# A software-pipelined transformer-like block in a loop over 16 images: the loop's turn moved inside the tile stage, one group mean issued a product earlier, and the copying of image borders spread over eleven slots

## What was changed

The loop has one turn fewer and its body is rotated: it begins inside the tile stage. TensorE and ScalarE turn before slot 10 of the 35, VectorE before slot 15. What came before is written out ahead of the loop, the remainder behind it. TensorE runs one of the seven whitening products ahead of the group mean instead of two. The 16 column copies are issued four a slot in slots 13 to 16, and the two row copies are cut by tile row into 14, two a slot in slots 18 to 24.

```diff
+COLUMNS_AT, ROWS_AT = 13, 18
...
+PE_TURN, ACT_TURN, DVE_TURN = 10, 10, 15
...
+    def rebase(self, i):
+        self.base = i * self.per
...
-        cp_col, cp_img = sig("columns_copied", 2 * TY * 16), sig("rows_copied", 2 * 16)
+        cp_col, cp_img = sig("columns_copied", 2 * TY * 16), sig("rows_copied", 2 * (TY - 1) * 16)
...
-            def image_rows(n):
+            def image_rows(n, bands):
                 sp.wait_ge(cp_col.sem, cp_col.at(n))
-                sp.dma_start(img[TX:PT, 0:2, :, :], img[0:PT - TX, TR:TR + 2, :, :]).then_inc(cp_img.sem, 16)
-                sp.dma_start(img[0:PT - TX, 2 + TR:, :, :], img[TX:PT, 2:4, :, :]).then_inc(cp_img.sem, 16)
+                for ty in bands:
+                    upper, lower = slice(ty * TX, (ty + 1) * TX), slice((ty + 1) * TX, (ty + 2) * TX)
+                    sp.dma_start(img[lower, 0:2, :, :], img[upper, TR:TR + 2, :, :]).then_inc(cp_img.sem, 16)
+                    sp.dma_start(img[upper, 2 + TR:, :, :], img[lower, 2:4, :, :]).then_inc(cp_img.sem, 16)
...
-                        if s == XP_AT + TWO + 1:
-                            image_columns(n)
-                        if s == XP_AT + TWO + 3:
-                            image_rows(n)
+                        if COLUMNS_AT <= s < COLUMNS_AT + TY // 2:
+                            image_columns(n, range(2 * (s - COLUMNS_AT), 2 * (s - COLUMNS_AT) + 2))
+                        if ROWS_AT <= s < ROWS_AT + TY - 1:
+                            image_rows(n, (s - ROWS_AT,))
...
                 if n is not None:
-                    whiten(n, (0, 1))
+                    whiten(n, (0,))
                 group_mean(i, 1, 7)
                 if n is not None:
-                    whiten(n, (2, 3, 4))
+                    whiten(n, (1, 2, 3, 4))
...
-            sample_tiles(0, None)
+            first_tiles(0, None)
             last_tiles(0, None)
             far_sample(0)
-            with pe.Fori(0, N - 1) as i:
-                windows(i, i + 1)
-                sample_tiles(i + 1, i)
+            windows(0, 1)
+            first_tiles(1, 0)
+            with pe.Fori(0, N - 2) as i:
                 last_tiles(i + 1, i)
                 far_sample(i + 1)
+                windows(i + 1, i + 2)
+                first_tiles(i + 2, i + 1)
+            last_tiles(N - 1, N - 2)
+            far_sample(N - 1)
             windows(N - 1, None)
             rest(N - 1)
...
+            windows(0, 1)
+            slots(1, 0, range(0, DVE_TURN))
+            with dve.Fori(0, N - 2) as i:
+                ownm.rebase(i + 1)
+                owne.rebase(i)
+                slots(i + 1, i, range(DVE_TURN, TR * SHIFTS))
                 far_sample(i + 1)
+                windows(i + 1, i + 2)
+                slots(i + 2, i + 1, range(0, DVE_TURN))
```

More of the change, by code:

```diff
@@ L428, in load_x, with image_columns @@
                 sp.dma_start(y1, a["x"][bass.ds(n, 1)].rearrange("a c n -> c (a n)")).then_inc(x_in.sem, 16)
-            def image_columns(n):
+            def image_columns(n, bands):
                 sp.wait_ge(xp_s.sem, xp_s.at(n))
-                for ty in range(TY):
+                for ty in bands:
                     p0 = ty * TX
@@ L531, in _ @@
             load_x(0)
-            image_columns(0)
-            image_rows(0)
+            image_columns(0, range(TY))
+            image_rows(0, range(TY - 1))
             next_x(1)
@@ L1002, in project_windows, with first_tiles @@
                 mm.then_inc(y2_p.sem, 1)
-            def sample_tiles(n, i):
+            def first_tiles(n, i):
                 pe.wait_ge(o_s.sem, o_s.at(n, 0))
                 project(n, 1, 0)
[L1007 to L1028, removed]
@@ new lines, in first_tiles, with slots @@
+                slots(n, i, range(0, PE_TURN))
+            def slots(n, i, which):
+                for s in which:
+                    c, dy = s // SHIFTS, s % SHIFTS
+                    if dy == 0 and c + 1 < TR:
+                        project(n, c + 1, 1)
+                    if s < TR * SHIFTS - 1:
+                        sum_taps(n, c, dy)
+                    if i is not None and 2 * s != CONV_Q[-1]:
+                        after_windows(i, 2 * s)
+                    if dy == 0 and c:
+                        turn_sum(n, c - 1)
+                    elif dy == 1:
+                        if c + 1 == TR:
+                            pe.wait_ge(nf_d.sem, nf_d.at(n))
+                            nc.tensor.transpose(ps[0:1, 7, 0:PT], near[0:PT, NEAR:NEAR + 1], ident[0:PT, 0:PT]
+                                                ).then_inc(nf_p.sem, 1)
+                        if c:
+                            project_out(n, c - 1)
+                    elif dy == 4 and c + 2 < TR:
+                        project(n, c + 2, 0)
+                    if i is not None and 2 * s + 1 != CONV_Q[-1]:
+                        after_windows(i, 2 * s + 1)
@@ L1030, in last_tiles @@
             def last_tiles(n, i):
+                slots(n, i, range(PE_TURN, TR * SHIFTS))
                 k = CHUNKS - 1
@@ L1340, in aggregated, with first_tiles, slots, last_tiles @@
                                      ).then_inc(ag_s.sem, 1)
-            def sample_tiles(n, i):
+            def first_tiles(n, i):
                 copy_offsets(n, 1, 0)
-                for c in range(TR):
+                slots(n, i, range(0, ACT_TURN))
+            def slots(n, i, which):
+                for s in which:
+                    c, dy = s // SHIFTS, s % SHIFTS
                     ahead = c + 1 < TR
[L1346 to L1367, removed]
+                    if c and dy == 0:
+                        taps_sum(n, c - 1)
+                    elif c and dy == 1:
+                        turned_sum(n, c - 1)
+                    elif c and dy == 2:
+                        sampled(n, c - 1)
+                    if ahead and dy == 0:
+                        copy_offsets(n, c + 1, 1)
+                    elif ahead and dy == 2:
+                        exp_mask(n, c + 1)
+                    if i is not None:
+                        after_windows(i, 2 * s)
+                    if ahead and 0 < dy < 3:
+                        hats(n, c + 1, dy - 1)
+                    elif c + 2 < TR and dy == 4:
+                        copy_offsets(n, c + 2, 0)
+                    if i is not None:
+                        after_windows(i, 2 * s + 1)
+            def last_tiles(n, i):
+                slots(n, i, range(ACT_TURN, TR * SHIFTS))
                 taps_sum(n, TR - 1)
@@ L1393, in _ @@
                 before_last(s, 0)
-            sample_tiles(0, None)
-            last_tiles(0)
+            first_tiles(0, None)
+            last_tiles(0, None)
             far_sample(0)
[L1397 to L1400, removed]
-                far_sample(i + 1)
+            windows(0, 1)
+            first_tiles(1, 0)
+            with act.Fori(0, N - 2) as i:
+                own.rebase(i + 1)
+                last_tiles(i + 1, i)
+                far_sample(i + 1)
+                windows(i + 1, i + 2)
+                first_tiles(i + 2, i + 1)
+            own.rebase(N - 1)
+            last_tiles(N - 1, N - 2)
+            far_sample(N - 1)
             own.end()
@@ new lines, in slots @@
+                    if s == 0:
+                        dve.wait_ge(cp_img.sem, cp_img.at(n))
+                        alone(dve)
+                    multiply(n, c, dy)
+                    if dy == 0:
+                        by_row(n, c, 1 if c else 2)
+                    elif c and dy == 1:
+                        by_row(n, c, 2)
+                    if ahead and dy == 3:
+                        sum_mask(n, c + 1)
+                        norm_mask(n, c + 1)
+                    if i is not None:
+                        after_windows(i, 2 * s)
@@ new lines, in slots @@
+                    if ahead and dy == 1:
+                        shift_mask(n, c + 1)
+                    if c and dy == 3:
+                        sampled_stats(ownm, n, c - 1)
+                    if not ahead and dy == 0:
+                        V.tensor_reduce(near[0:PT, NEAR:NEAR + 1], near[0:PT, 0:NEAR], AX.X, ALU.add).then_inc(nf_d.sem, 1)
+                    if not ahead and dy == 4:
+                        dve.wait_ge(nf_p.sem, nf_p.at(n))
+                        far_flag(n)
+                    if i is not None:
+                        after_windows(i, 2 * s + 1)
@@ L2019, in rest @@
+                    if ahead and dy == 4:
+                        rows_by_mask(n, c + 1)
+                        by_row(n, c + 1, 0)
             def rest(i):
@@ L2032, in _ @@
                 before_last(s, 0)
-            sample_tiles(0, None)
+            slots(0, None, range(0, TR * SHIFTS))
             far_sample(0)
-            with dve.Fori(0, N - 1) as i:
-                windows(i, i + 1)
-                sample_tiles(i + 1, i)
-                far_sample(i + 1)
+            windows(0, 1)
+            slots(1, 0, range(0, DVE_TURN))
```

(8 more changed lines are left out.)

## What the kernel has to compute

```python
x = x + _L0_conv_ref(_gn(x), ...)   # whitening by power iterations on the covariance
x = x + _L1_conv_ref(_gn(x), ...)   # deformable 3x3 convolution (DCNv3)
x = x + _L2_conv_ref(_gn(x), ...)   # attention in 7x7 windows, then between windows
x = x + _L3_conv_ref(_gn(x), ...)   # masked 3x3 convolution

# _L1: the sampling, for each of 16 groups and 9 points
xproj = inp @ in_w + in_b
...
offset = x1 @ off_w + off_b
mask = softmax((x1 @ mask_w + mask_b).reshape(N, H, W, G, P), -1)
samp = (v00 * (1 - wx) + v01 * wx) * (1 - wy) + (v10 * (1 - wx) + v11 * wx) * wy
out = einsum('hwpc,hwp->hwc', samp, m)
out = out @ out_w + out_b

# _L2: inside each window of 49 pixels and a token, 16 heads
dots = einsum('bhid,bhjd->bhij', q * scale, k)
out = einsum('bhij,bhjd->bhid', softmax(dots), v)
...                                  # then attention between the 64 windows, and w_out

# _gn: 32 groups of 4 channels
return ((g - mean(g)) / sqrt(var(g) + eps)).reshape(v.shape)
```

## The kernel as it stood

| what | before |
|---|---|
| measured, median of 3 | 9387.29 us |
| profiled execution, its own time | 9381.39 us |
| span of the profile | 9379.5 us |
| PE busy | 7921.2 us (84%) |
| DVE busy | 7347.3 us (78%) |
| ACT busy | 4158.8 us (44%) |
| share of the span in the chain that ended last | PE 60%, DVE 23%, issue 11%, ACT 5% |
| DVE idle before line 1850 (attention's result into its buffer) until a transfer of windows_out is done, whole run | 12.1 us in 12 waits |

### Profiler output for the unedited kernel

How to read it: one execution, slowest core, us unless ns; L and a number is a source line. 1 busy time by engine, 2 the same in 40 slices (tenths; PEclk the granted TensorE clock), 3 DMA queues, 4 the chain that set the end, 5 groups by cost and what they waited for, 6 DMA issues and landing times.

```text
span 9379.5 us, 289665 instructions
## 1 busy us (share of the span) xinstructions
PE 7921.2 (84%) x123582; PEld 4467.3 (48%) x123582; DVE 7347.3 (78%) x9217; ACT 4158.8 (44%) x7020; POOL 191.4 (2%) x253
## 2 busy tenths in 40 slices
PE   6457898888988898898889889898988989898897
PEld 6324545454454545444454544445454444545454
DVE  2478887978887887888788788888978888897873
ACT  0034545444454545445454544545454454545432
POOL 0000000000000000000000000000000000000000
PEclk7579999999999999999999999999998999999998
DMA  5000111111021111102011110201111020111101
GB/s 121 0 20 17 50 37 45 42 44 48 26 56 31 51 33 46 46 27 59 28 51 33 47 46 28 60 27 50 33 48 45 29 60 27 49 33 49 45 26 56
DMA packets 231851, 391.62 MB, mean 42 GB/s; under 512 B 26736, under 2 KB 168016, under 8 KB 223312
## 3 DMA queue, kind: packets, MB, share of 16 engines
q1 hardware_dynamic: 230544, 372.67, 14.2%
HBM read 190.38 MB, written 130.55 MB: 34 GB/s over the span
## 4 chain that ended last, share of the span: by engine, by line
PE 60%; DVE 23%; issue 11%; ACT 5%; DVEq 1%; DMA 0%; SPq 0%; POOL 0%; ACTq 0%; POOLq 0%
PE ps L900 11%; PE ps L699 9%; PE ps L765 7%; DVE arena L1737 4%; PE ps L1001 4%; PE ps L798 4%; PE ps L991 3%; PE ps L814 3%; DVE arena L1792 3%; PE ps L773 3%; PE ps L787 2%; PE ps L721 2%; DVE arena L1715 2%; DVE arena L1720 2%; DVE arena L1832 2%
## 5 line engine op out<-in xcount | busy, mean ns | idle before, releaser
L900 PE MATMUL ps<-arena,ident 64*64 64x512 f32 x5600 | 1661.1, 645 | 320.7 <-DVE arena L1737 320.7
L902 PE MATMUL ps<-arena,ident 48*64 48x512 f32 x5600 | 1664.3, 646 | 0.0
L1737 DVE TENSOR_TENSOR arena<-arena 112x2560 f32<-112x2560 f32 x560 | 1577.9, 2819 | 15.7 <-PE ps L902 9.7
L900 PEld LDWEIGHTS ps<-arena,ident 64*64 64x64 f32 x5600 | 463.6, 141 | 1288.8 <-issue 1279.1
L765 PE MATMUL ps<-arena,wqk 128*128 128x400 f32 x2048 | 879.8, 546 | 150.3 <-DVE arena L1841 108.8
L699 PE MATMUL ps<-vp,convw 128*128 128x448 f32 x2016 | 832.3, 551 | 19.2 <-ACT vp L1327 19.2
L814 PE MATMUL ps<-arena 64*64 64x33 f32 x32768 | 635.1, 225 | 118.8 <-issue 76.2
L1243 ACT ACTIVATE arena<-ps 112x864 f32<-112x864 f32 x224 | 199.4, 890 | 1137.4 <-PE ps L721 1132.7
L1720 DVE TENSOR_TENSOR arena<-arena 112x576 f32<-112x576 f32 x896 | 679.3, 758 | 31.0
L1826 DVE COPY arena<-ps 128x400 f32<-128x400 f32 x512 | 292.8, 572 | 520.8 <-PE ps L765 520.4
L1832 DVE TENSOR_REDUCE arena<-ps 128x16 f32<-128x800 f32 x512 | 505.0, 986 | 242.1 <-PE ps L787 238.1
(11 more groups left out here) (301 smaller groups left out, 12773.2 us busy)
## 6 DMA issues: line engine op xcount, KB each, us to landing
windows_out<-arena SPq DMA_DIRECT2D x1024, 100.0 KB
arena<-windows_out SPq DMA_DIRECT2D x224, 256.0 KB, 3.9
arena<-windows_out SPq DMA_DIRECT2D x224, 192.0 KB, 3.3
arena<-in_wqk SPq DMA_DIRECT2D x16, 2048.0 KB, 8.0
arena<-in_x_t SPq DMA_DIRECT2D x16, 1568.0 KB, 11.0
arena<-in_x SPq DMA_DIRECT2D x16, 1568.0 KB, 7.3
arena<-arena SPq DMA_DIRECT2D x32, 784.0 KB
out_x<-xb SPq DMA_DIRECT2D x112, 224.0 KB, 2.0
```

The source lines that it names most:

```text
L900: nc.tensor.matmul(ps[half, 3, :], ident[0:SLOT, 0:SLOT], prod[0:SLOT, ring(c, dy), dx, :], start=(s < 2), stop=(s >= TAPS - 2), skip_grou ...
L902: mm = nc.tensor.matmul(ps[half, 4, :], ident[SLOT:PT, SLOT:], prod[SLOT:PT, ring(c, dy), dx, :], start=(s < 2), stop=(s >= TAPS - 2), ski ...
L1737: V.tensor_tensor(prod[0:PT, ring(c, dy), :, :].rearrange("p k (n e) -> p k n e", e=CG), taps.to_broadcast([PT, SHIFTS, N64, CG]), for_tap ...
```

## Expected

The prediction took the kernel to be bound by whichever engine is last at a join. It summed 63 us saved, less 39 for turns, plus 5 for copies: 29 us less, 9358 us, range 9325 to 9385.

## Timing with the edit

The edit hardly moved the run time (-0.29%).

The changed kernel took 9366.06 us, the median of nine runs (9356.16 to 9374.64), against 9388.51 us for nine runs of the kernel before beside them: a ratio of 0.9971, with a 95% interval of 0.9962 to 0.998. That is 0.29% less, about 27 us, and inside the predicted range of 9325 to 9385 us. The ratio is not the quotient of the two medians, which lie 22.45 us apart; 27 us is what the ratio makes of 9388.51 us.

A forecast was written before the change was run, and what follows sets the result against it.

The forecast's parts named there:

- The turn at the joint: Between last output product and next whitening: moving the loop's turn takes out 3.92 us of issue before VectorE's first instruction, 14 times.
- The group mean issued after one whitening product and not after two: At the joint: one whitening product fewer ahead lets the gather end before the whitening products do, 0.6 us a turn.
- TensorE's turn at slot 10: In the tile stage: little room there, so a turn of 3.4 to 3.9 us costs 2.2 to 2.7 us.
- ScalarE's turn: Loop turn in the tile stage: ScalarE is 44% busy and hides its own turn, so no cost was charged.
- VectorE's turn at slot 15: In the tile stage: falls between two waits for TensorE, so most of it fits; 0.5 us charged.
- The sum of the costs: All engines' turns at their new places: about 3 us, 13 times, 39 us.
- The border copies matter little: Window transfers: VectorE waits for them only 12.1 us in the whole run; spreading the copies gives back perhaps 5 us.
- The strongest way to the other side: Three turns stall others through two product buffers, 5.5 us a turn, and code loads slower: 9400 us; chance of slower 0.08.

## Review

### Why the prediction was right, and which of its steps were not

The kernel became 0.29% faster. The main cause: VectorE's loop turn, the branch back to the start of its loop, no longer stands at the joint, between one image's last output product and the next image's whitening. The stretch from that output product to the first query product fell from 10.71 to 5.57 us a turn, 72 us in 14 turns, and with VectorE's turn alone put back there it was 11.37 us. About 47 us came back elsewhere. That as much as 25 us stayed in the profiled executions depends on the spread copies too: with the turn moved and everything else as before the kernel took 9391.82 us against 9395.96, ratio 0.9995 (0.9986 to 1.0005), and with the other two parts and no moved turn 9404.97 us, ratio 1.0012 (1.0003 to 1.0022). Neither half brings what the two bring together.

In what follows slots are the 35 tile slots of a turn, and pairs are the 32 pairs of attention windows, counted from 0. TensorE and ScalarE now turn before slot 10, VectorE before slot 15.

- **The turn at the joint, forecast to give 3.92 us: right, and more.** Of 5.14 us saved, 3.7 are the shorter wait up to the first whitening product (4.61 to 0.89 us). 1.4 are a faster way from there to the first query product: TensorE had stood 4.6 us and then ran 4.1 us at half its clock, and now runs at full clock throughout. The forecast had no term for the clock.
- **The group mean issued after one whitening product and not after two, forecast to give 0.6 us: wrong in sign.** With the turn moved, the joint is 5.12 us with two whitening products ahead of the mean and 5.56 us with one. The forecast read from the kernel before that two such products take 3.20 us and keep the mean waiting. That was at half clock; with the turn moved they take 1.77 us, the statistics are ready before the second ends, and after one product TensorE stands 0.48 us for them. With the loop turned as before it doesn't help either: there the mean comes earlier, but the whitening products behind it then end last, 5.24 us at half clock.
- **TensorE's turn at slot 10, forecast to cost 2.2 to 2.7 us: wrong.** It shows nowhere; TensorE waits 0.98 us for ScalarE at that point in both kernels. What costs there is ScalarE's turn, of which the forecast said that it hides itself: a gap of 1.24 us ahead of the copies that free the accumulators, 0.7 us of which reach TensorE. With ScalarE turned one slot earlier, where it stands idle anyway, slot 9 to 10 went from 11.69 back to 10.95 us. An engine that is 44% busy can still be late at one place.
- **VectorE's turn at slot 15, forecast to cost 0.5 us: about right.** It stands 2.36 us, and slots 15 to 18 take 40.30 us with it and 39.75 without.
- **The sum of the costs, 39 us, came to 42 us in slots 8 to 18 (14 x 3.01), for other reasons.** 0.7 us a turn is ScalarE's turn ahead of slot 10, and by the few turns at full clock another 0.6 us behind it (slots 10 to 14 in 54.6 and 54.8 us, against 53.9 and 54.2 with ScalarE a slot earlier). About 0.55 is VectorE's. Of the rest a part is the clock: 5.6 us at half speed in slots 10 to 14 against 4.1. What is left, under 1 us a turn, is not attributed.
- **"The border copies matter little", a gain of 5 us: wrong.** With the copies of before put back into the changed kernel it took 9390.93 us against 9395.96, ratio 0.9993 (0.9981 to 1.0005) against the change's 0.9971 (0.9962 to 0.998); so with the turn moved, spreading them is worth about 0.2%, 20 us, most of what the change gains. The wait for the windows' transfers, 12.1 us, from which the forecast was made, is not how they cost. They cost through TensorE's code. The place of the turn fixes where TensorE's blocks of code end, as the places of its gaps show: they differ between kernels with the loop turned at slot 10 and at the end, and are the same within each kind. With the turn moved, two blocks end in the midst of 64 equal products in pairs 16 and 17 of the windows, where 16 column copies, two row copies and the results held up behind them are moved together. TensorE stops there, always at the same two products of its program, until 1.1 to 1.7 us after a late code packet has landed: 1.75 us in one turn, 35 to 41 us over 14 turns. In one such pair the clock falls to 0.81 of full speed, and pairs 16 to 18 take 24.05 and 24.55 us in the two kernels with the old copies, against 19.80 before and 20.15 with the copies spread. The packet of pair 16 starts about 28 products later in TensorE's own program when the copies come in one go (2688 and 2690 against 2661), so it is the packet that is late. Which of the transfers holds it up is open; the two large row copies by themselves, issued later, do not.
- **The strongest way to the other side** was that the three turns stall one another through the product buffers, 5.5 us a turn, and that the code is loaded more slowly. The slots grew by 3.0 us, and the parts above account for most of that without such a chain. Slower loading of code is what happened with the old copies, in the windows and not in the slots.

The forecast's time, 29 us less, was near the measured 27 because errors cancel. In the profiled executions the joint gave 72 us where 63 were forecast, and slots 8 to 18 cost 42 us where 39 were. The windows cost 18 us more where the forecast had a gain of 5: pairs 20 and 21 alone grew by 32 us, most of it the clock's loss, which was not in the forecast. The stretch from the windows to slot 8, on which the forecast had no term, gave back 11 us. By parts of the change it is no better: the copies, worth some 20 us, were put at 5, and the turn alone, from which the forecast's terms make 16 us (14 x 3.92 less 39), gave 4 us by the medians and nothing that can be told. That the sum came out right is in part luck.

On the turn itself, the Trainium skill (Runtime: NRT & Kernel Launch, "Instruction fetch mechanics") says that a taken branch whose target isn't in the current two pages forces a fetch before the engine goes on, and that code is refilled in blocks of 16 KiB. The traces agree: the profile of the changed kernel counts 1004 code packets with 16.45 MB, 16 KB each, and a turning branch takes ScalarE about 2.7 us and VectorE 2.7 to 4.3 us, where the forward skip over the unused branch took VectorE 0.48 us. The same section says that crossing a block is mostly hidden. The traces agree only in part: gaps of 0.7 to 1.5 us in the midst of equal products, which end 1.1 to 1.8 us after a code packet has landed, come to 49 us in 14 turns of the kernel before (pairs 2, 6 and 14 above all) and to 18 us in the changed one, and in the burst a single one reached 3.9 us. How much of these 31 us reached the time is not settled; pair 2 lost 15 us of gaps, and pairs 2 and 3 together are 7 us shorter in 14 turns.

### What to carry to other kernels

A loop's turn can cost an engine a reload of code: here 2.7 to 4.3 us for VectorE and ScalarE, nothing that shows for TensorE at slot 10. Put it, for each engine by itself, where that engine has been waiting for another; the busy share doesn't tell, the idle time at that very instruction does. Moving it also moves every later code load against the data transfers, so look afterwards for gaps of "issue" (time in which an engine waits for nothing that the profile shows) in the midst of a run of equal products, and spread the transfers that stand there. A sum read from a stretch at half clock doesn't hold once the change lifts the clock there. Measure the parts of a change together and apart: here the turn alone brought nothing that could be told, the rest alone made the kernel 0.12% slower, and the whole made it 0.29% faster.

### What the runs showed of the hardware

- VectorE's turning branch took 3.6 to 4.3 us from the branch to the next instruction at the end of the tile stage, in the three kernels that have it there, and mostly 2.7 us before slot 15; ScalarE's took 2.7 us on average in both places. Why VectorE's differs is open. It is not that three engines load code at once: with VectorE alone turning there it still took 3.87 us.
- Of that time only a part is idle: 2.36 us of VectorE's 2.7 and 1.2 us of ScalarE's 2.7. Before slot 15 VectorE's branch starts 0.67 us before its last instruction ends. At the joint it starts 0.65 us after that, and VectorE stands 4.8 us in all.
- TensorE's gaps of over 0.7 us inside a run of equal products, 254 in eight traces, each end 1.1 to 1.8 us after a 16 KB code packet has landed, and come at fixed places of its program. Where the border copies were issued in one go and the packet fell among them, it started about 28 products later than with the copies spread.
- TensorE was granted half its clock in pairs 20 and 21 of the windows in some turns and not in others of the same kernel (10.3 and 7.2 us for the same pair), with the same instructions ahead. Between pairs 19 and 23 it came to 44 us in the kernel before, 103 us in the changed one, 104 us with VectorE turned at the end, 117 us with the rows copied whole, but 50 us with ScalarE a slot earlier. What decides it is not settled. The 32 us by which pairs 20 and 21 grew are as much as the net gain.
